# First layer norm's modulation columns as 32 one-column products on TensorE, and the projection weights loaded between them

**Profiler page.** One profiled execution on the slowest core, in us unless ns is written; L12 is line 12 of the kernel. 1 busy time (PEld: TensorE's weight loads), 2 busy tenths in 40 slices (PEclk: granted clock), 3 DMA queues, 4 the chain that ended last, 5 costly groups with the idle time before them and its releaser, 6 DMA issues.

```text
span 1173.8 us, 29386 instructions
## 1 busy us (share of the span) xinstructions
PE 1143.5 (97%) x11804; PEld 975.1 (83%) x11804; DVE 952.3 (81%) x1548; ACT 624.4 (53%) x1192; POOL 417.0 (36%) x477
## 2 busy tenths in 40 slices
PE   5899999999999999999999999999999999999998
PEld 4666677676888888888888888888888888888887
DVE  8987877778878797889779877988797789779654
ACT  7535555555655555555545545555454556555442
POOL 1322345446334243335224422434242434235000
PEclk9999999999999999999999999999999999999999
DMA  9400111123001010011001101101010111000011
GB/s 353 168 2 3 55 52 46 39 67 146 21 19 37 19 38 30 25 37 37 18 20 37 37 20 35 37 19 36 20 37 18 36 31 43 18 19 1 14 59 73
DMA packets 26208, 53.40 MB, mean 45 GB/s; under 512 B 2032, under 2 KB 4080, under 8 KB 25840
## 3 DMA queue, kind: packets, MB, share of 16 engines
q1 hardware_dynamic: 26096, 51.93, 13.1%
HBM read 44.06 MB, written 7.86 MB: 44 GB/s over the span
## 4 chain that ended last, share of the span: by engine, by line
PE 90%; DVE 7%; ACT 2%; issue 1%; POOL 0%; ACTq 0%; POOLq 0%
PE banks L1546 48%; PE banks L1557 24%; PE banks L1359 4%; PE banks L1361 4%; PE banks L1360 4%; DVE mp L1119 2%; PE banks L1483 1%; PE banks L1477 1%; PE banks L1351 1%; PE banks L1653 1%; DVE wa L981 1%; PE banks L1465 0%; PE banks L1346 0%; DVE stage L936 0%; PE banks L1438 0%
## 5 line engine op out<-in xcount | busy, mean ns | idle before, releaser
L1546 PE MATMUL banks<-h,wb 128*128 (+1 forms) x2688 | 299.1, 273 | 2.0 <-ACT banks L791 1.5
L1546 PE MATMUL banks<-h,wa 128*128 (+1 forms) x2688 | 299.3, 273 | 1.0 <-ACT banks L791 1.0
L1546 PEld LDWEIGHTS banks<-h,wb 128*128 128x128 f16 x2688 | 262.5, 98 | 33.6 <-ACT banks L791 2.1
L1546 PEld LDWEIGHTS banks<-h,wa 128*128 128x128 f16 x2688 | 262.6, 98 | 32.6 <-ACT banks L791 1.3
L1233 DVE SCALAR_TENSOR_TENSOR mp<-mp,banks 128x512 f32<-128x512 f32 x128 | 84.6, 686 | 53.0 <-ACT mp L815 50.5
L1192 DVE SCALAR_TENSOR_TENSOR xs<-banks,xs 128x512 f32<-128x512 f32 (+1 forms) x124 | 98.5, 815 | 1.5 <-PE banks L1557 1.5
L1359 PE MATMUL banks<-wa 128*128 128x256 f16 (+1 forms) x320 | 95.4, 298 | 2.1 <-DVE wa L1082 2.0
L1360 PE MATMUL banks<-wa 128*128 128x256 f16 (+1 forms) x320 | 95.4, 298 | 0.0
L1361 PE MATMUL banks<-wa 128*128 128x256 f16 (+1 forms) x320 | 95.3, 298 | 0.0
L449 POOL TENSOR_TENSOR ht<-ht 128x256 f32<-128x256 f32 x28 | 20.4, 729 | 200.8 <-DVE ht L1049 200.8
L1557 PE MATMUL banks<-wa,mp 128*128 128x256 f16 x672 | 91.7, 273 | 0.0
(11 more groups left out here) (202 smaller groups left out, 2206.5 us busy)
## 6 DMA issues: line engine op xcount, KB each, us to landing
stage<-codes SPq DMA_DIRECT2D x48, 256.0 KB
stage<-scales SPq DMA_DIRECT2D x48, 256.0 KB
h<-wmod SPq DMA_DIRECT2D x6, 1024.0 KB, 12.7
xs<-x SPq DMA_DIRECT2D x8, 512.0 KB, 12.8
out<-xs SPq DMA_DIRECT2D x16, 256.0 KB, 2.3
wa<-w SPq DMA_DIRECT2D x2, 1792.0 KB, 7.4
h<-wqkv SPq DMA_DIRECT2D x3, 1024.0 KB, 14.2
w<-wb SPq DMA_DIRECT2D x4, 448.0 KB, 3.0
```

The lines of the kernel that those rows point to most:

```text
L1546: ins = T_.matmul(out_, w[ws], h[hs], start=start and m == 0 and th == 0 and k == 0, stop=False, skip_group_check=True)
```

**Timings so far.**

| what | value |
|---|---|
| time, median of 3 runs | 1177.48 us (1175.81 to 1180.4) |
| the profiled execution: its time, its span | 1175.56 us, 1173.8 us |
| PE busy over the span | 1143.5 us (97%) |
| DVE, ACT, POOL busy | 952.3, 624.4, 417.0 us |
| PE busy in 0 to 11 us, 11 to 19 us | 0.00, 5.39 us |
| PE busy in 36 to 43 us, 43 to 58 us, 58 to 63 us | 5.19 of 7, 12.24 of 15, 2.94 of 5 us |
| PE busy in 78 to 94 us, in 126 to 200 us | 15.80 of 16, 72.53 of 74 us |
| moved by DMA in 11 to 19 us | 387 GB/s |

**Computes.**

```python
mod = (_silu(L0_c) @ L0_wmod).reshape(L0_c.shape[0], 6, 1, -1)   # (1,512) @ (512, 3072)
sa, ca, ga, sb, cb, gb = ...
ga, gb = sign * max(abs, 0.25)
h = layernorm(x) * (1 + ca) + sa
x = x + ga * (lightning_attention(h @ Wqkv + bqkv) @ Wout + bout)     # 16 heads of 32, decayed linear attention
h = layernorm(x) * (1 + cb) + sb
x = x + gb * ffn(h)          # gelu(h Wg^T) * (h Wu^T) @ Wd^T, hidden 4096, 4-bit weights with block scales
```

**Change tried.** TensorE makes the columns of `sa` and `ca` (first layer norm) and of `sb` straight from the loaded weights (`mod_columns_whole`): four accumulating one-column products for each of four columns, 16 for each vector. VectorE's sums for these three are gone; those for `ga`, `cb` and `gb` stay. wqkv 0 is loaded ahead of wmod 1. In the slots the read-out is cut in two, and its state part goes ahead of the state update (in slot 0 the sixteen products of `sb` stand between the parts, and the update behind both). The columns and the layer-norm transposes of slot 1 to 2 stand elsewhere; the product of the output bias with the gate goes from VectorE to GpSimd, its scaled copy to ScalarE; `lo1(2)` goes behind `guard`, `lo1(3)` behind the scores' mask. Decoding of the first weights is cut in two steps in different slots. The diff, cut:

```diff
             def load_wmod(j):
-                wait(sp, colsum_done, j - 2)
+                if j > 2:
+                    sp.wait_ge(*((col_mm, j - 2) if j < 5 else (colsum_done, 1)))
                 sp.dma_start(wm_in[j % 3], wm[:, :, MODS.index(PIECES[j]), :]).then_inc(in_wmod[j % 3], 16)
 
             xv = x.rearrange("(v c p) n -> v p c n", p=P, c=2)
@@ -342,8 +343,8 @@
 
             load_x(0)
             load_wmod(0)
+            load_wq(0)
             load_wmod(1)
-            load_wq(0)
             load_wmod(2)
             load_wq(1)
             load_wq(2)
...
             ln1_rstd(2, 2)
+            pool.wait_ge(gates_done, 1)
             for r in range(2, R):
                 mask_cut(r)
+            pool.wait_ge(in_rows, 32)
+            TT(bga, bga, ga_bc, ALU.mult).then_inc(bga_done, 1)
...
                         qk_out(n // 2 + 1, i)
+                        if n == 0 and i == 2:
+                            act.wait_ge(bga_done, 1)
+                            nc.scalar.activation(bias16, bga, ACT.Copy, scale=W_SCALE * ATT_SCALE).then_inc(bias_hi, 1)
...
             normalise1(1)
-            mod_sum(0)
-            mod_sum(1)
             wq_split(0)
             columns(0)
-            mod_sum(2, range(2))
             for k in range(KT):
                 dve.wait_ge(hhi_first, k + 1)
                 V.tensor_tensor(h1_hl[:, 1, k, 0:UT], B[k][:, 0:UT], h1_hl[:, 0, k, 0:UT],
                                 ALU.subtract).then_inc(hlo_first, 1)
+                if k in (1, 2):
+                    mod_sum(2, range(k - 1, k))
             mod_sum(2, range(2, KT))
...
             dve.wait_ge(in_rows, 32)
             v_out(0)
-            lo1(2)
             dve.wait_ge(mod_row, 1)
             guard(ga_bc, ht2[0], ht2[1])
+            lo1(2)
             v_out(1)
...
-                pre, even = divmod(n - PRE_SLOT, 2)
+                pre = (n - PRE_SLOT) // 2
                 if n < NCH - 1:
                     decayed_k(n)
-                if n == 0:
-                    lo1(3)
+                if n == 2:
+                    columns(1)
+                elif n == 4:
+                    mod_sum(5, range(2, KT))
+                elif n > PRE_SLOT and n % 2 == 0:
+                    pre_values(pre)
                 dve.wait_ge(sc_mm, n + 1)
                 if n == 0:
                     dve.wait_ge(mask_done, R)
                 V.tensor_tensor(pr[:, :], low_banks, mask[:, :], ALU.mult).then_inc(pr_done, 1)
-                if n == 1:
-                    mod_sum(3, range(1, KT))
-                if 4 <= n + 3 < NCH:
+                if n + 3 < NCH:
                     lo1(n + 3)
                 if n == NCH - 1:
                     lo2(n - 3)
@@ -1132,15 +1147,9 @@
                                                ALU.mult).then_inc(wo_f, 1)
                     normalise1(4)
                     att_lo(0)
-                    split_qk(1, 0)
-                    mod_sum(3, range(1))
-                    split_qk(1, 1)
-                    V.tensor_tensor(bga, bga, ga_bc, ALU.mult).then_inc(gates_done, 1)
-                    split_qk(1, 2)
-                    dve.wait_ge(gates_done, 2)
-                    dve.wait_ge(wo_f, KT)
-                    link0(V.tensor_scalar(bias16, bga, W_SCALE * ATT_SCALE, None, ALU.mult))
-                    split_qk(1, 3)
+                    for i in range(4):
+                        split_qk(1, i)
+                    dve.wait_ge(bias_hi, 1)
                     V.scalar_tensor_tensor(bias16[64:P, :], bga[64:P, :], W_SCALE * ATT_SCALE, bias16[64:P, :], ALU.mult,
                                            ALU.subtract).then_inc(bias_done, 1)
...
-                if n in (1, 3):
-                    mod_sum((4, 5)[n // 2])
-                if even == 0 and 0 <= pre <= GU:
-                    pre_decode(pre)
                 if n < NCH - 2 and n % 2 == 1:
+                    if n == 1:
+                        mod_sum(4, range(2))
                     v_out(n + 1)
+                    if n == 1:
+                        mod_sum(4, range(2, KT))
+                    elif n == 3:
+                        mod_sum(5, range(2))
+                    else:
+                        pre_bits(pre)
                     v_out(n + 2)
-                if n == 1:
-                    columns(1)
...
+            def mod_columns_whole(j, ln):
+
+                pe.wait_ge(in_wmod[j % 3], 16 * (j // 3 + 1))
+                pe.wait_ge(silu_done, 1)
+                for k in range(KT):
+                    col = j % 3 * KT + k
+                    for q in range(KT):
+                        w = wm_in[j % 3][:, q, k * P:(k + 1) * P]
+                        if ln == 1:
+                            w = wm_in[j % 3][:, q, :].rearrange("p (j q two) -> p j two q", j=2, two=2)[:, k // 2, k % 2, :]
+                        ins = T_.matmul(B[(5, 7)[ln]][:, col:col + 1], w, sil[:, q:q + 1], start=q == 0, stop=q == KT - 1)
                 ins.then_inc(col_mm, 1)
...
-            mod_columns(0, 0)
+            mod_columns_whole(0, 0)
             for c in range(2):
                 pe.wait_ge(norm1_done, c + 1)
                 for k in range(KT):
                     ins = T_.transpose(B[k][:, c * C:(c + 1) * C], ht1[c][:, k * P:(k + 1) * P], ident[:, :])
                     if c == 1:
                         ins.then_inc(lt_first, 1)
-            mod_columns(1, 0)
+            mod_columns_whole(1, 0)
...
-            def read_out(n):
+            def read_state(n):
 
                 pe.wait_ge(qd_done, n // 2 * KT + KT)
                 pe.wait_ge(Sc_done, n + 1)
@@ -1476,6 +1503,9 @@
                         rows = slice(HD * r, HD * r + HD)
                         T_.matmul(B[6][rows, k * P:(k + 1) * P], Sc[rows, n % 2, k * HD:(k + 1) * HD],
                                   qd[n // 2 % 2][rows, k, n % 2 * C:(n % 2 + 1) * C], start=(k == 0), stop=False, skip_group_check=True)
+
+            def read_chunk(n):
+
                 pe.wait_ge(pr_done, n + 1)
                 for k in range(KT):
                     for r in range(R):
@@ -1489,15 +1519,18 @@
 
                 state = n < NCH - 1
                 if 1 < n < NCH - 1:
-                    if n == 2:
-                        pe.wait_ge(col_done, 2)
                     if n == 5:
                         pe.wait_ge(mod_row, 2)
-                    ln2(n - 2)
+                    if n > 2:
+                        ln2(n - 2)
                 if state:
                     transpose_k(n)
+                if n == 2:
+                    mod_columns(4, 1)
                 scores(n)
-                if n == NCH - 1:
+                if n == 2:
+                    pe.wait_ge(col_done, 2)
+                if n in (2, NCH - 1):
                     ln2(n - 2)
                 if n > 0:
                     if n == 1:
@@ -1508,13 +1541,16 @@
                     else:
                         pe.wait_ge(x1_done, n - 1)
                     out_proj(n - 1)
-                if state:
-                    state_update(n)
                 if n == 0:
                     pe.wait_ge(mod_row, 1)
-                read_out(n)
-                if n == 1:
-                    mod_columns(3, 1)
+                read_state(n)
+                if n == 0:
+                    mod_columns_whole(3, 1)
+                elif state:
+                    state_update(n)
+                read_chunk(n)
+                if n == 0:
+                    state_update(n)
...
                     mod_row_mm(1)
@@ -1528,9 +1564,6 @@
                 if n + 4 < NCH:
                     pe.wait_ge(kv_done, n + 1)
                     ln1(n + 4)
-                if n == 1:
-                    mod_columns(4, 1)
```

More of the change, by code:

```diff
@@ L198, in adaln_block_kernel @@
         lt_first, hm_first, hhi_first, hlo_first = (sem(n) for n in ("lt_first", "hm_first", "hhi_first", "hlo_first"))
-        bias_done = sem("bias_done")
+        bga_done, bias_hi, bias_done = sem("bga_done"), sem("bias_hi"), sem("bias_done")
         stats2_done, rstd2_done, norm2_done = (sem(n) for n in ("stats2_done", "rstd2_done", "norm2_done"))
@@ L827, in chunk @@
                     unit = None
-                    if j == 2 and not first:
+                    if j == 2:
                         unit = (c, UNITS - 1, par)
@@ L832, in chunk @@
                     q_out(s)
+                    if first and j == 2:
+                        act.wait_ge(lt_done[1], NCH)
+                        act.wait_ge(wo_mm, NCH)
                     if unit:
@@ L878, in chunk @@
                     z_hi(s + 1, 1, pieces)
[L879 to L883, removed]
             chunk(0, 0, first=True)
@@ L1036, in v_out, with decode_bits @@
                                        ALU.add).then_inc(v_done, 1)
-            def decode(i, w, base, k):
+            def decode_bits(i, w, base, k):
                 bits = w[:, 1024:2048].bitcast(I32)
@@ L1047, in decode, with decode_values @@
```

(26 more changed lines are left out.)

**Effect.** Run time stayed within half a per cent, up by 0.34%.

The changed kernel took 1182.1 us, median of 5 runs (1180.05 to 1182.23), against 1177.48 us before: a ratio of 1.0034, 95% interval 1.0019 to 1.0048. It is slower by some 4 us. Its profiled execution took 1180.05 us with a span of 1178.3 us, 4.5 us over that of before. The other four executions took 1181.81 to 1182.23 us, at a mean granted clock of 0.997 against 0.999 in the profiled one.

A forecast was written before the change was run, and what follows sets the result against it. The prediction took TensorE to bound most of the span, VectorE and the loads the head. It summed 1.5 us lost, 2.8 and 2.2 us gained to -3.5 us: 1174.0 us, 8 times in 10 between 1168.5 and 1179.5 us.

The forecast's parts named there:

- the head: Start of the kernel, to about 36 us: between 0.5 us gained and 4 us lost, likeliest 1.5 us lost.
- earlier continuous work should bring the rise forward: In the head: TensorE, slow until 24.79 us before, turns fast sooner through earlier unbroken work, repaying up to 3 us.
- the slow case: In the head, clock not risen: the scale's sixteen products run to 21 to 23 us, first projection matmul at 24 us.
- The wait of the scale's products for their weights: In the head: the scale's weights take the place of the projection's, landed at 13.05 us; only then can its products run.
- Slots 0 to 2: VectorE's sums leave the state update's and projections' waits, TensorE gets 4.1 us for 1.03 us saved: together 2.8 us gained.
- Later slots: After slot 2: the state's read-out fills the wait for the low part, 0.2 us each, 2.2 us gained.
- The strongest way to end slower: All 32 products at the slow clock, the head's 4 us and 2 us of late VectorE work not repaid: 1179.5 us.

**Why the prediction was wrong.**

The forecast was 3.5 us faster, 1174.0 us with a range to 1179.5 us; the kernel took 1182.1 us, 4 us slower than before.

**The main cause of the slowdown** is the head: the first layer norm's 32 one-column products (shift and scale) run on a slow TensorE, one after the other, on the path to the first projection. They took 6.99 and 6.83 us, the columns were ready at 23.06 us instead of 16.76 us, and the first projection matmul began at 24.87 us instead of 18.77 us. With VectorE's sums, the short products and the load order of the head put back, and all the rest of the change kept, the kernel took 1175.52 us, 6.6 us less than the changed one and a ratio of 0.9982 (0.9972 to 0.9992) to the kernel before. So the products in the head cost 6 to 6.6 us, and the rest of the change gains some 2 us. Slow is told here by durations, 0.43 us for a product against 0.24 us in slot 0; the column of the granted clock reads 1.00 throughout the head.

**The step that failed: "earlier continuous work should bring the rise forward".** The prediction priced sixteen products at 7.4 us slow and 4.1 us fast (measured: 6.99 and 3.9 us), and it had the slow case's first projection matmul at 24 us. But it took as likeliest that TensorE would be fast by the second sixteen, and put the head at 1.5 us lost instead of 6. The rise did not come forward: TensorE was busy from 7.61 to 23 us without a gap, and its matmuls became fast at 29.5 us, 4.6 us after the wide ones (256 columns) had begun. In the profiled executions of six kernels with these products that distance was 4.2 to 6.8 us, in two without them 6.0 and 6.3 us. When 60 wide products ahead of them had made TensorE fast, the first sixteen took 4.12 us, and then, at 10.8 us, the granted clock fell to 0.50 in the middle of uninterrupted one-column work; the second sixteen took 6.83 us again, and the whole kernel 1179.18 us. The Trainium skill, TensorE: Matmul & The Clock Gate, section "What's actually happening", says that the gate goes by how busy the PE has recently been, 1.2 GHz when idle and 2.4 GHz after sustained work. The traces agree where wide matmuls ran; where the one-column products ran they do not, for the profile counts the PE as busy for 3.20 us of the 3.20 us ahead of that fall, and the measurement decides.

**The wait of the scale's products for their weights, until some 13 us, did not bind.** TensorE finished the first sixteen and the transposes only at 16.2 us. With the old order of the loads alone, the first projection matmul came at 25.07 us and the time was 1182.53 us: no difference. The weights of the projection, 2.8 us earlier, were worth nothing either, as VectorE then stood idle for 9.6 us.

**Slots 0 to 2: 2.8 us forecast, 1.4 us in the profiled executions.** The mechanism held: VectorE's sums left the chain, and slot 1 fell from 20.27 to 15.71 us. The terms that the prediction names, three sums of 0.7 to 0.8 us and 2.3 to 2.5 us of other waits against 3.1 us more on TensorE, come to about 1.5 us, not 2.8. Mis-sized beside that was slot 0, 3.0 us longer (18.03 instead of 15.05 us). The sixteen products of `sb`, the shift of the second layer norm, took 3.9 us there on the path, and behind them the clock was 0.50 for 3.4 us, which at half speed costs an estimated 1.7 us; the prediction had no such term. With `sb` made by VectorE's sums again, the clock stayed at 1.00 there, and the kernel took 1179.78 us, 2.3 us less than the changed one.

**Later slots: 2.2 us forecast, 2.1 us lost** (slot 3 to 15: 180.7 us before, 182.8 us after). The gain forecast, from reading the state out ahead of its update, is real: with the update ahead of the read-out again, the kernel took 1187.19 us, 5 us more than the changed one. But the prediction left out another part of the diff, the last step of decoding the feed-forward weights, moved to the head of the even slots, where VectorE is what comes next: TensorE then waits up to 0.9 us for the splits (VectorE's parting of float32 results into float16 halves). With that step put back in the odd slots the kernel took 1179.14 us, and slots 3 to 15 took 180.2 us; from slot 6 to 13 it took 108.2 us against 110.3 us before, 0.3 us gained in each slot where 0.2 us was forecast.

**The strongest way to end slower was named rightly**, all 32 products at the slow clock, but with 1179.5 us it was too cheap. Its own figures don't give that time: 4 us and 2 us lost make 1178.5 us with both gains of the slots (2.8 and 2.2 us) and 1183.5 us with neither. It also counted 4 us for a head that costs 6 to 6.6, though it had the first projection matmul 5.2 us later, and none of what slot 0's clock and the decoding step cost.

Open: from slot 12 to 15 the mask products (VectorE's product of scores and mask, one in each slot) are 38.7 us apart after, against 37.4 us before. With the decoding's last step put back they are 38.9 us apart, so its place doesn't explain this 1.3 us, the larger part of what the later slots lost, and no run told it apart. Nor was a kernel made in which TensorE is kept fast all the way through the head, so that the products would cost little there with a fast clock is argued and not shown.

**What to carry to other kernels.**

A weighted sum of a matrix's rows, moved from VectorE to TensorE as one-column products, is priced at the clock of the stretch where it lands: here 0.24 us for each product when fast, 0.43 us when slow, read from the rows of such a stretch. Don't book a rise of the clock for them: in this kernel 15 us of such products and transposes ended slow. Look, too, at what stands beside them: in all six profiled executions with sixteen of them in slot 0, a stretch of 3.4 or 6.8 us at half clock began during them or shortly behind. And go through the diff for each engine's list: a step moved to the head of a slot costs what that engine's next customer waits, however small its share.

**What the runs showed that was not expected.**

- One-column float32 products, back to back with no gap, stood where the granted clock fell: to 0.50 at 10.8 us, 3.2 us into them and 9.5 us into uninterrupted work, with 60 wide products ahead of them in the head; and to 0.50 from 53.4 us, 1.3 us behind 3.9 us of them, in slot 0 of the changed kernel. Without those of slot 0, the clock from 45 to 66 us stayed at 1.00.
- The stretch at half clock in slot 0 had one of two lengths. It was 3.4 us in the changed kernel's profiled execution and in that of the kernel with only the decoding moved back, where the fall came 1.3 and 0.9 us behind the products. It was some 6.8 us in the four others with these products (old head, old order of loads, wide products ahead, state update moved back), where the fall came 2.1 to 2.9 us after the first of them and they took 4.6 to 5.4 us instead of 3.9.
- The mean clock went with the time: four runs of the kernel with the decoding moved back had 0.999 and took 1176.98 to 1177.64 us, eight had 0.997 and took 1179.09 to 1179.87 us. The profiled executions of before and after, 1.00 and 0.999, thus lie at the shorter end of their runs. Runs of the kernel before also had mean clocks down to 0.994; where the clock fell in them no trace shows.
- Two kernels had a further stretch at half clock in slot 15: 280.2 to 283.7 us with `sb` made by VectorE's sums, 285.9 to 289.7 us with the state update moved back. What brings it is open.
- At the start, the granted clock stands at 1.00 in the windows although matmuls of 256 columns start 0.21 us apart, as in stretches at 0.50, and not 0.11 us apart as later; below 1.00 it went in the first 40 us only in the kernel with 60 wide products ahead, behind a first rise. There the durations tell the clock, and not that column.
